# Moving the first attribute loads of an edge stage into the preparation stage, with a new order of the layer-norm steps

**Profile.** The page is one execution under the profiler, slowest core; times in us unless marked ns, Lnnn a source line. Parts: engine busy times, 40 slices in busy tenths (PEclk is TensorE's granted clock), DMA queues, the critical chain, the costliest instruction groups (busy, mean ns, idle before and its releaser), DMA issues.

```text
span 1764.0 us, 29977 instructions
## 1 busy us (share of the span) xinstructions
PE 1681.5 (95%) x8713; PEld 1055.3 (60%) x8713; DVE 930.0 (53%) x1853; ACT 867.3 (49%) x1707; POOL 572.7 (32%) x524
## 2 busy tenths in 40 slices
PE   2799999999999998897999999999999999999997
PEld 1577777777777776774566654444444444444554
DVE  6488888888888888454666654222222222222111
ACT  3577788787777884455566652222222222221111
POOL 2677777777777773543000012000000000000000
PEclk6799999999999998997899999999999999999999
DMA  7444444444444450001000000000000000000101
GB/s 192 107 118 119 118 119 118 118 117 118 117 118 118 116 144 7 21 24 44 10 1 1 1 1 0 1 1 1 1 0 1 1 0 1 0 1 1 29 15 31
DMA packets 74221, 90.42 MB, mean 51 GB/s; under 512 B 16479, under 2 KB 59809, under 8 KB 74127
## 3 DMA queue, kind: packets, MB, share of 16 engines
q0 software_dynamic: 22304, 58.80, 12.0%
q1 hardware_dynamic: 50965, 29.60, 6.8%
q10 hardware_dynamic: 868, 0.95, 0.2%
HBM read 79.68 MB, written 10.03 MB: 51 GB/s over the span
## 4 chain that ended last, share of the span: by engine, by line
PE 52%; ACT 0%; DVE 0%; POOL 0%; issue 0%; POOLq 0%
PE ps_term L1166 46%; PE ps_count L1176 4%; PE ps_count L1219 1%; PE ps_count L1208 0%; ACT counts L1235 0%; POOL cols_rep L1143 0%; DVE term L1346 0%; DVE val L1298 0%; ACT low_sum L1244 0%; DVE acc L1309 0%; DVE hot_part L1290 0%; DVE hot_key L1290 0%; POOL counts L1145 0%; POOL fullest L1146 0%; POOLq L753 0%
## 5 line engine op out<-in xcount | busy, mean ns | idle before, releaser
L1166 PE MATMUL ps_term<-term,counts 125*128 125x512 f16 x3750 | 884.5, 383 | 0.0
L1166 PEld LDWEIGHTS ps_term<-term,counts 125*128 125x128 fp8e4 x3750 | 367.8, 98 | 442.0 <-issue 2.2
L604 POOL DMA_INDIRECT hg<-h_nodes,src_of x440 | 479.1, 1089 | 154.5 <-issue 133.5
L629 PE MATMUL psG<-w,hid 128*128 128x256 f32 x1760 | 428.1, 386 | 0.0
L629 PEld LDWEIGHTS psG<-w,hid 128*128 128x128 f32 x1760 | 318.0, 191 | 71.8 <-ACT psG L666 33.1
L1298 DVE SCALAR_TENSOR_TENSOR val<-ps_term,inv_deg,low_sum 125x256 f32<-125x256 f32 x150 | 72.6, 484 | 506.5 <-ACT low_sum L1244 506.4
L1244 ACT ACTIVATE low_sum<-ps_term,inv_deg 125x256 f32<-125x256 f32 x150 | 70.8, 472 | 397.3 <-PE ps_term L1166 397.3
L711 DVE TENSOR_TENSOR sums<-sums,psA 125x257 f32 x440 | 184.8, 420 | 47.6 <-DVE sums L711 46.1
L1176 PE MATMUL ps_count<-hot_key,hot_part 128*128 128x125 f16 x625 | 168.8, 278 | 8.2 <-DVE hot_key L1290 6.9
L738 DVE SCALAR_TENSOR_TENSOR msg<-gate,hg 128x1024 f32<-128x1024 f32 x110 | 134.8, 1226 | 54.4 <-ACT gate L692 54.4
L678 ACT ACTIVATE msg_hi<-msg 128x1024 f16<-128x1024 f32 x110 | 116.7, 1060 | 93.2 <-DVE msg L738 92.4
(11 more groups left out here) (207 smaller groups left out, 1197.0 us busy)
## 6 DMA issues: line engine op xcount, KB each, us to landing
rT<-in_edge_attr_columns SPq DMA_DIRECT2D x440, 32.0 KB
hg<-h_nodes,src_of POOLq DMA_INDIRECT x440
x<-in_x SPq DMA_DIRECT2D x5, 560.0 KB
h_nodes<-h SPq DMA_DIRECT2D x5, 560.0 KB
y_nodes<-acc SPq DMA_DIRECT2D x12, 224.0 KB
out<-term SPq DMA_DIRECT2D x4, 560.0 KB
u<-in_L_gnn_U SPq DMA_DIRECT2D x1, 512.0 KB
out<-term SPq DMA_DIRECT2D x1, 448.0 KB
```

The lines of the kernel that those rows point to most:

```text
L604: pool.indirect_dma_start(out=hg[:, n % DEEP, j % NW, :], out_offset=None, in_=h_dram[:, :], in_offset=bass.IndirectOffsetOnAxis(ap=t.src_ ...
L629: last = nc.tensor.matmul(psG[:, j, :], hid[:, g.slot, j % 2, m, j // 2 * WIN:(j // 2 + 1) * WIN], w2[:, m, :], start=False, stop=(j % 2 = ...
L1166: return nc.tensor.matmul(ps[b % SL][:, 0:2 * D], pe_at, term[n][:, k, :], start=(k == 0), stop=(k == NT - 1))
```

**Old kernel.**

| | before |
|---|---|
| time, median of 3 runs | 1776.67 us (1775.59 to 1777.23) |
| the profiled execution: its time / its span | 1765.77 us / 1764.0 us |
| mean granted TensorE clock, share of full | 0.969 |
| TensorE busy | 1681.5 us, 95% |
| VectorE busy | 930.0 us, 53% |
| ScalarE busy | 867.3 us, 49% |
| GpSimd busy | 572.7 us, 32% |
| edge stage, second layer's matmuls (L629) | x1760, 428.1 us |
| edge stage, ScalarE's activation after the first layer (L684) | x220, 674 ns each, two per turn |
| attribute loads (L581) | x440, 32.0 KB each |

**Reference program.**

```python
h = jnp.maximum(_layernorm(x, axis=-1), 0.0)
gate = jax.nn.sigmoid(jax.nn.silu(edge_attr_64 @ W1 + b1) @ W2 + b2)
msg = gate * h[src]
aggr = jax.ops.segment_sum(msg, dst, num_segments=h.shape[0])
upd = jax.nn.silu(jnp.concatenate([h, aggr], axis=-1) @ U1 + c1) @ U2 + c2
x = x + (h + upd)
# second layer: layer norm, relu, a linear map with silu, six steps of
# term = segment_sum(term[src], dst) * inv_deg / i, a linear map, x = x + that
```

**Patch.** The attribute loads of one turn become a function, `load_columns`, which reads the turn's four row numbers by one call of a multiple register load instead of one load for each. The tile `rT` and its semaphores move from the edge stage to the enclosing scope, and on the branch of edges in order SyncE loads turns 0 and 1 in `prepare`, between its stores of h; the edge stage skips them. VectorE's layer norm is split into `gather_stats` and `spread`, and these and `finish` are interleaved with the steps on the ids in a new order. `first_i` of the node stage becomes a view of `rT`.

```diff
--- before.py
+++ after.py
@@ -102,6 +102,15 @@
         last.then_inc(raw_turned, 1)
 
 
+def load_columns(nc, sp, t, cols, turn, slot):
+    _, rows = nc.values_load_multi_w_load_instructions(
+        t.group_row[0:1, bass.ds(turn * NW, NW)], engines=[mybir.EngineType.SP], min_val=0, max_val=N_EDGES - GRP,
+        skip_runtime_bounds_check_because="a minimum with N_EDGES - GRP")
+    for j in range(NW):
+        sp.dma_start(t.rT[j % 2 * R:(j % 2 + 1) * R, slot, j // 2 * WIN:(j // 2 + 1) * WIN],
+                     cols[:, bass.ds(rows[j], WIN)]).then_inc(t.rec_in[slot], 16)
+
+
 def place_ids(dve, v, t, raw, raw_f, ps_ids, raw_in, raw_floats, raw_turned, again=0):
 
     for k in range(2):
@@ -113,7 +122,7 @@
     v.tensor_tensor(t.local_of[:, :], ps_ids[:, 1, 0:NG], t.group_first[:, :], ALU.subtract)
 
 
-def prepare(nc, t, x, src, dst, attr, in_order, cols_in_order, h_dram, ids_dram, W1, b1, W2, b2):
+def prepare(nc, t, x, src, dst, attr, attr_cols, in_order, cols_in_order, h_dram, ids_dram, W1, b1, W2, b2):
 
     with ExitStack() as ctx:
         sb = lambda n, s, d: ctx.enter_context(nc.sbuf_tensor(n, s, d))
@@ -148,7 +157,7 @@
             sem(n) for n in ("made", "prep_chain", "var_ready", "std_ready", "norm_ready", "h_ready", "h_out"))
         ids_copied, w_in, starts_set, rows_at, raw_floats, raw_turned = (
             sem(n) for n in ("ids_copied", "w_in", "starts_set", "rows_at", "raw_floats", "raw_turned"))
-        order_known, bucket_set, rows_ready = (sem(n) for n in ("order_known", "bucket_set", "rows_ready"))
+        order_known, bucket_set, rows_ready, group_rows_set = (sem(n) for n in ("order_known", "bucket_set", "rows_ready", "group_rows_set"))
         raw_in = [sem("src_raw_in"), sem("dst_raw_in")]
         ids_in, next_in, hot_made, histogram, falls_ready, groups_ready, ends_set, passed_ready, rows_set = (
             sem(n) for n in ("ids_in", "next_in", "hot_made", "histogram", "falls_ready", "groups_ready", "ends_set",
@@ -169,9 +178,24 @@
             for c in range(CHUNKS):
                 move(sp, xs[:, c * XC:(c + 1) * XC, :], x_v[:, c * XC:(c + 1) * XC, :], x_in[c])
             h_v = h_dram.rearrange("(n p) d -> p n d", p=P)
-            for c in range(CHUNKS):
+
+            def store(c):
                 sp.wait_ge(h_ready, c + 1)
                 move(sp, h_v[:, c * XC:(c + 1) * XC, :], hs[:, c * XC:(c + 1) * XC, :], h_out)
+
+            store(0)
+            sp.wait_ge(order_known, 1)
+            with sp.If(sp.value_load(t.unsorted[0:1, 0:1], min_val=0, max_val=N_EDGES) > 0):
+                for c in range(1, CHUNKS):
+                    store(c)
+            with sp.Else():
+                store(1)
+                sp.wait_ge(group_rows_set, 1)
+                load_columns(nc, sp, t, attr_cols, 0, 0)
+                store(2)
+                store(3)
+                load_columns(nc, sp, t, attr_cols, 1, 1)
+                store(4)
             sp.wait_ge(h_out, LAND * CHUNKS)
             sp.wait_ge(ids_copied, 32)
             sort_sync(sp)
@@ -201,7 +225,7 @@
             pool.wait_ge(rows_at, 1)
             gather_ids(pool, t, raw, (src, dst), raw_in)
             pool.wait_ge(rows_ready, 1)
-            pool.tensor_copy(t.group_row[:, :], row_f[:, 1, :])
+            pool.tensor_copy(t.group_row[:, :], row_f[:, 1, :]).then_inc(group_rows_set, 1)
             sort_gpsimd(pool)
 
         @block.tensor
@@ -256,17 +280,23 @@
             link = Link(dve, chain)
             v = nc.vector
 
-            def measure(c):
-                at = slice(c * XC, (c + 1) * XC)
+            def gather_stats(c):
                 dve.wait_ge(x_in[c], LAND)
                 for n in range(c * XC, (c + 1) * XC):
                     last = v.bn_stats(stats[:, n, :], xs[:, n, :])
                 link(last)
+
+            def spread(c):
+                at = slice(c * XC, (c + 1) * XC)
                 for n in range(c * XC, (c + 1) * XC):
                     last = v.bn_aggr(mv[:, n, :], stats[:, n, :])
                 link(last)
                 link(v.tensor_scalar(var[:, at], mv[:, at, 1], EPS, None, ALU.add))
                 v.reciprocal(nmr[:, at], var[:, at]).then_inc(var_ready, 1)
+
+            def measure(c):
+                gather_stats(c)
+                spread(c)
 
             def finish(c):
                 at = slice(c * XC, (c + 1) * XC)
@@ -300,32 +330,43 @@
 
             link(v.tensor_scalar(passed[:, 0, :], t.cols_all[0:NT, 0:NG], end, None, ALU.is_ge))
             v.tensor_scalar(passed[:, 1, :], t.cols_all[0:NT, 0:NG], end, room, ALU.is_ge, ALU.mult).then_inc(passed_ready, 1)
+            gather_stats(0)
             dve.wait_ge(starts_set, 1)
             at = start_f[0:IDW, :]
             link(v.tensor_tensor(at, at, ps_start[0:IDW, 0:IDC], ALU.add))
             link(v.tensor_scalar(at, at, float(N_EDGES - GRP), None, ALU.min))
             v.tensor_copy(t.row_at[0:IDW, :], at).then_inc(rows_at, 1)
-            measure(0)
-            measure(1)
+            spread(0)
+            gather_stats(1)
             finish(0)
+            spread(1)
             dve.wait_ge(rows_set, 1)
             v.tensor_copy(t.unsorted[:, :], ps_row[:, 1, NG:NG + 1]).then_inc(order_known, 1)
             link(v.scalar_tensor_tensor(out=row_f[:, 0, :], in0=t.cols_all[:, 0:NG], scalar=float(GRP), in1=ps_row[:, 1, 0:NG],
                                         op0=ALU.mult, op1=ALU.add))
             v.tensor_scalar(row_f[:, 1, :], row_f[:, 0, :], float(N_EDGES - GRP), None, ALU.min).then_inc(rows_ready, 1)
+            gather_stats(2)
             finish(1)
-            for c in range(2, CHUNKS):
-                measure(c)
-                if c > 2:
-                    finish(c - 1)
-            finish(CHUNKS - 1)
+            spread(2)
             dve.wait_ge(rows_ready, 1)
             link(v.tensor_tensor(t.group_first[:, :], row_f[:, 0, :], row_f[:, 1, :], ALU.subtract))
             link(v.tensor_scalar(t.group_first[:, :], t.group_first[:, :], t.place[:, 0:1], FAR, ALU.is_gt, ALU.mult))
+            finish(2)
+            measure(3)
             dve.wait_ge(bucket_set, 1)
             link(v.scalar_tensor_tensor(out=t.group_first[:, :], in0=t.group_bucket[:, :], scalar=float(P),
                                         in1=t.group_first[:, :], op0=ALU.mult, op1=ALU.add))
-            place_ids(dve, v, t, raw, raw_f, ps_ids, raw_in, raw_floats, raw_turned)
+            finish(3)
+            measure(4)
+            dve.wait_ge(raw_in[0], 16 * IDC)
+            v.tensor_copy(raw_f[:, 0, :, :], raw[:, 0, :, :]).then_inc(raw_floats, 1)
+            finish(4)
+            dve.wait_ge(raw_in[1], 16 * IDC)
+            v.tensor_copy(raw_f[:, 1, :, :], raw[:, 1, :, :]).then_inc(raw_floats, 1)
+            dve.wait_ge(raw_turned, 1)
+            v.tensor_copy(t.src_of[:, :], ps_ids[:, 0, 0:NG])
+            dve.wait_ge(raw_turned, 2)
+            v.tensor_tensor(t.local_of[:, :], ps_ids[:, 1, 0:NG], t.group_first[:, :], ALU.subtract)
             sort_vector(dve)
 
 
@@ -547,7 +588,7 @@
         sem = lambda n: ctx.enter_context(nc.semaphore(n))
         w1, w2, b1c = t.w1, t.w2, t.b1c
         hg = sb("hg", [128, DEEP, NW, D], FP32)
-        rT = sb("rT", [2 * R, DEEP, 2 * WIN], FP32)
+        rT, rec_in = t.rT, t.rec_in
         hid = sb("hid", [128, 2, 2, 2, 2 * WIN], FP32)
         gate = sb("gate", [128, NW, D], FP32)
         msg = sb("msg", [128, NW, D], FP32)
@@ -561,7 +602,6 @@
                  "msg_ready", "high_ready", "low_ready", "hot_ready", "sum_done", "sum_added"]
         (chain, opened, up_done, hid_ready, half_done, gate_done, seeded, gate_ready,
          msg_ready, high_ready, low_ready, hot_ready, sum_done, sum_added) = (sem("m_" + n) for n in names)
-        rec_in = [sem(f"rec_in{q}") for q in range(DEEP)]
         hg_in = [sem(f"hg_in{q}") for q in range(DEEP)]
         DEPTH = 3
         LOADS = NW * 16
@@ -569,24 +609,21 @@
 
         @block.sync
         def _(sp):
-            def loads(attr):
+            def loads(cols, here_already):
                 def step(back):
                     g = back(0)
-                    if g is None:
+                    if g is None or (isinstance(g.n, int) and g.n < here_already):
                         return
 
                     need(sp, up_done, g.n - (DEEP - 1))
-                    for j in range(NW):
-                        row = sp.value_load(t.group_row[0:1, bass.ds(g.n * NW + j, 1)], min_val=0, max_val=N_EDGES - GRP)
-                        sp.dma_start(rT[j % 2 * R:(j % 2 + 1) * R, g.deep, j // 2 * WIN:(j // 2 + 1) * WIN],
-                                     attr[:, bass.ds(row, WIN)]).then_inc(rec_in[g.deep], 16)
+                    load_columns(nc, sp, t, cols, g.n, g.deep)
 
                 pipeline(sp, TURNS, DEPTH, step, DEEP)
 
             with sp.If(sp.value_load(t.unsorted[0:1, 0:1], min_val=0, max_val=N_EDGES) > 0):
-                loads(cols_in_order)
```

(9 more changed lines are left out.)

**Estimate beforehand.** The prediction took TensorE to set the edge stage's pace, so gains at its start move the kernel's end one for one. Sum: 8.1 us from preloading minus 1 us at the handover gives 7.1, so 1769.5 us, range 1765.5 to 1773.5.

**Effect.** Change in run time: -0.66%.

The change made the kernel faster, by more than was forecast: median 1765.22 us (1752.61 to 1770.48) against 1776.47 us (1762.61 to 1778.95), 20 runs each. The ratio is 0.9934, with a 95% interval of 0.9911 to 0.9957.

What follows compares the result with a forecast made beforehand.

Steps and rivals of the forecast that it cites:

- TensorE sets the pace of the edge stage, so its start moves one for one to that stage's end: Edge stage: first-layer products 5.59 us apart without gaps, so first turns' gain or loss moves the stage's end one for one.
- Loading both turns ahead takes 8.1 us off the start, and perhaps half a us more by the clock: Edge stage start: turn 1 starts near 53.5 instead of 61.6 us; a full-clock first second layer may return half a us.
- Turn 2's attributes bring no new wait: Edge stage: issued from about 50.3 us, they land near 56, before TensorE finishes turn 1 and turn 0's second layer.
- The start of the edge stage comes 1 us later, since SyncE has more to issue before it: Stage handover: h finishes two to three us earlier, but SyncE's list carries the last store to about 42 to 44; charged 1 us.
- So the kernel's end moves one for one with that start: Whole kernel: whatever the edge stage's first turns gain or lose moves the kernel's end equally, 7.1 us in sum.
- The one register load per turn is worth nothing: Later edge-stage turns: one register load per turn gains nothing, since SyncE isn't the limit.
- The rival: Stage handover: branch and register loads delay the last store 8 to 10 us, everything starts later, 1778 us; chance of slower 0.04.

**Why the prediction missed.**

The main cause of the measured outcome is that TensorE no longer waits for the first two turns' attributes. With these loaded in the preparation stage and the layer norm left in its old order, the time from the edge stage's first matmul to turn 2 fell from 23.0 to 11.8 us and the kernel's from 1762.94 to 1756.80 us. The rest came from the layer norm's new order, which readied h earlier and gave part of the later stage start back (1756.80 to 1752.91 us). These times are from kernels in which one long GpSimd instruction of the diffusion stage was cut short; without the cut the whole change measured 1776.47 to 1765.22 us.

- **TensorE sets the pace of the edge stage, so its start moves one for one to that stage's end: right.** Turn 2 began 6.9 us earlier, the node stage 7.1 us, and from turn 2 to the node stage it took 617.6 to 617.8 us in all eight traces.
- **Loading both turns ahead takes 8.1 us off the start, and perhaps half a us more by the clock: mechanism right, size too small.** It took 10.7 us off (21.8 to 11.1 from the first matmul to turn 2). The missing part is TensorE's clock. With the idle gaps of 6.3 and 3.1 us gone, turn 1's first layer ran in 1.13 instead of 2.08 us and turn 0's second layer in 3.72 instead of 4.58, and even turn 0's first layer took 1.24 instead of the 2.08 that the sum assumed.
- **Turn 2's attributes bring no new wait: right.** They were issued from 52.45 us, and TensorE began turn 2 at 61.24 with no wait for them.
- **The start of the edge stage comes 1 us later, since SyncE has more to issue before it: far too small.** It came 3.8 us later. The last h was ready 2.5 us earlier, as forecast, but its store stood behind turn 1's loads in SyncE's list and its issue ended at 43.30 instead of 41.64 us, within the 42 to 44 us that the forecast saw. That is 1.7 us. The other 2.1 us had no term at all: h landed 3.0 us behind the last issue before and after, but SyncE then needed 3.8 instead of 1.6 us to end the stage, and this growth lies behind a branch, where one 8 KB piece of instructions was transferred. That this transfer is the cause was not tried. With the old order of the layer norm the longer list cost 5.3 us.
- **So the kernel's end moves one for one with that start: this is the step that failed.** That the start was worth what the sum said is luck: the two mis-sized terms cancelled, 10.7 - 3.8 = 6.9 us against 7.1. The time still came out 11.25 us shorter, because two terms behind the start were put at nothing.
  - First, the tail of the node stage ran at the lower clock level for less time: from its first cast to the counting stage 148.4 us instead of 153.0 (149.2 instead of 151.2 with the GpSimd addition cut). In eight traces this stretch took 151.2 to 153.0 us in the three whose node stage began at 686 to 687 us and 148.2 to 149.3 us in the five that began earlier. But each kernel has one trace, while single runs of one kernel spread over 2.6 to 6.2 us. The late start that was made by holding the changed kernel up (151.4 us) was traced in the slowest of its six runs, and both traces of the old kernel also lie above their medians (1765.77 against 1764.26 us for the lower group, 1764.68 against 1762.94 with the addition cut). In the medians, holding the changed kernel up by 7.9 us at turn 2 cost 8.1 (on two chips). So it is not shown that an earlier start makes this stretch shorter; a part of it can be the draw of the clock, and the cause stays open.
  - Second, both kernels fall into two groups of times some 13 us apart, by whether one VectorE instruction begins just before or just after a GpSimd addition of 13.9 us. Before had 4 of 20 runs in the lower group, after 7 of 20, which can be chance, and within the groups the change was worth 10.8 and 9.8 us. Cutting the addition to 0.7 us left one group in each kernel, 1762.94 and 1752.91 us, and a difference of 10.0. So of the measured 11.25 us about 1.2 are the odds of the collision; by the traces of these two kernels 7.6 lie at the start and some 2 in the node stage's tail.
- **The one register load per turn is worth nothing: agrees with the runs.** It was not run alone, but no stretch of the edge stage behind turn 2 was shorter with it, to 0.2 us.
- The rival, a last store that lands 8 to 10 us later because branch and register loads hold SyncE, didn't come: the store was issued 1.7 us later and the stage started 3.8 us later.

The Trainium skill (TensorE: Matmul & The Clock Gate, "What's actually happening") states that the activity window behind the clock runs freely and doesn't start with the kernel. The traces here fit that: turn 0's second layer took 4.58 us in one execution of the old start and 5.93 in another, and six runs of the changed kernel with the cut addition spread over 5.6 us, from a mean granted clock of 0.979 to one of 0.973.

**What to carry to other kernels.**

Work moved ahead of a stage boundary is paid in the issue list of the engine that closes the boundary. Put the last transfer that the next stage waits for first (here the stage then started 1.6 us earlier), price the list by issues and register loads, not by the pitch of a loop that contains both, and look at what the engine does between the landing and the boundary. When a gap in front of TensorE closes, count the clock as well as the gap, and price the matmuls behind it at the level that they will then run at. Before reading a stretch of a few us out of one trace for each kernel, look where the traced run lies among the kernel's runs. Before comparing two medians, look whether the single times fall into groups, and compare group with group, or remove what makes them.

**What the runs showed of the hardware.**

- A GpSimd tensor_tensor over 125x6400 fp32 took 13.7 to 13.9 us and held a VectorE tensor_tensor of 0.42 us until its end. Whether that costs anything hung on 0.2 us: 10.66 us of TensorE idle when `low_sum` came 0.11 us behind the start, none when it came 0.08 us ahead. Behind the idle time the granted TensorE clock was 0.50 for 3.4 us and 0.87 for 4 us more, by our estimate 2.2 us of work at the full clock; with the 10.66 us this makes 12.9, and the groups lie 12.4 to 13.5 us apart.
- SyncE issued a 32 KB attribute transfer in 0.6 us once its row was in a register. From the end of the issue before to the first transfer behind a register load of four values it needed 1.6 us in the preparation stage, behind the stores of h, but only 0.5 us between two turns of the edge stage (54.92 to 55.43 us).
- With the changed list in front, SyncE took some 2.5 us from a branch to the end of the preparation stage, in five traces, and 0.5 us with the old one, in three.
